# Second attention: keys and queries laid out in memory by part, row and head, keys fetched in three loads

## The chip, the core and the metric

The kernel runs on one core of a Trainium2 chip. Its time is the device time of one execution in microseconds (us). A core has five engines that run their own instruction streams and wait for each other by semaphores: TensorE (PE, matmuls, with PEld for its weight loads), VectorE (DVE), ScalarE (ACT), GpSimd (POOL) and SyncE (SP), which here only issues DMAs. The DMAs are carried out by 16 DMA engines.

## The reference

Two layers act on x, 128 sequences of 64 tokens with 128 numbers each. Each layer is an attention followed by a mixture of experts. The change touches the second layer's attention alone:

```
q = x @ Wq.T + bq;  k = ctx @ Wk.T + bk;  v = ctx @ Wv.T + bv     # 16 heads of 8 numbers
scores = (q . k  +  q . pos_k[t, s]) / sqrt(8)                    # for each of 64 x 64 pairs t, s
scores = where(mask == 0, lowest, scores);  attn = softmax(scores), 0 where masked
out = (attn . v  +  attn . pos_v[t, s]) @ Wo.T + bo;  x = x + out
```

## The kernel before, in words

The program runs its phases one after the other: first attention with routing, first experts, second attention (`phase_c`), second experts. In `phase_c` the 8192 tokens are worked in 16 tiles of 512 tokens (8 sequences), on all engines in the same order of tiles: `slots` writes out the first tile and the last three, and between them runs a loop whose body holds two tiles. In each tile TensorE works 8 groups of scores; work for the next tile (its keys, queries and mask) and for the tile before (its weighted sums and its output) is written in between these groups.

Scores need more precision than a bf16 matmul gives. So each fp32 key and query is split into three bf16 parts, and six products of parts are summed (`TERMS`): the contraction has six blocks of 16 rows, 96 partitions in all, and the block of term t holds on the key side the part `TERMS[t][1]` and on the query side the part `TERMS[t][0]`. Two heads share a block of 16 rows (8 numbers each); there are 8 pairs of heads (HP), and the sources have 128 partitions, 8 pairs by 16 rows (DP).

Keys and queries are made with 128 partitions (`k_p`, `q_p`: 128 partitions, 3 parts, 1024 or 512 columns of bf16). To bring them from (pair, row) on the partitions to row on the partitions with the pairs one behind the other, SP writes them to memory and reads them back, in `spread` (L1164 to L1177), one tile ahead. It works the keys first and then the queries, and of each first part 0 and then parts 1 and 2 together: it waits for the part (`qk_p1` or `qk_p3`), stores it to `k_scratch` or `q_scratch` (L1171), waits until it is stored, and issues one load for each term that uses it (L1177) into `k_ops` or `q_ops`, double-buffered by `par`. In memory a part lies as it did in SBUF: 128 rows, each a pair and a row, of 2 KB for keys and 1 KB for queries. A load takes 16 partitions with 8 runs each.

What orders the work around this: part 0 of the keys is made by VectorE (`first_part`, L1391), the rest by GpSimd (L1150) and part 2 by GpSimd (`third_part`, L1155), behind which GpSimd issues the gathers of the tile after next. TensorE starts a tile at L1649 with waits for all key loads, all query loads and the mask; the first matmul behind them is L1528. In group 2 of a tile it works the weighted sums of the tile before (`attend`, L1616, and `position_values`, L1604, 256 matmuls of one line) and then the transposes (L1575) of the next tile's normalised rows `xn` (made by VectorE at L1372). From these come ScalarE's and VectorE's copies, then the next tile's queries and their parts.

Of the kernel before, what the change touches and what calls it, by code (L numbers as in the profile page):

```python
# [10 lines left out]
F32, F32R, BF16, I32 = mybir.dt.float32, mybir.dt.float32r, mybir.dt.bfloat16, mybir.dt.int32  # L11
# [5 lines left out]
P = 128  # L17
# [4 lines left out]
W = TPS * P  # L22
# [157 lines left out]
def since(i, n):  # L180

    return not isinstance(i, int) or i >= n
# [797 lines left out]
HP = H // 2  # L980
DP = 2 * HD
# [3 lines left out]
MASKED, FLOOR = -1e30, -1e29  # L985
TERMS = ((0, 0), (0, 1), (0, 2), (1, 0), (1, 1), (2, 0))
KT = len(TERMS) * DP
QK_SCALE = HD ** -0.5
VW = 4 * DP
SQ = 2 * DP  # L990
# [2 lines left out]
class AttentionConstants:  # L993


    def __init__(self, nc, ctx):
# [7 lines left out]
        self.pick = sb("pick", [P, QB, P], BF16)  # L1004
        self.posk = sb("posk", [KT, S, 2, S], BF16)
        self.posv = sb("posv", [P, (2 * S + 1) * DP])
# [67 lines left out]
def phase_c(nc, g):  # L1074
# [4 lines left out]
    with ExitStack() as ctx:  # L1079
# [3 lines left out]

        ps_s, ps_t, ps_m, ps_o, ps_z = bank[0:4], bank[4], bank[5], bank[6], bank[7]

        q_scratch = nc.dram_tensor("c_q_parts", [3, P, W], BF16).ap()
        k_scratch = nc.dram_tensor("c_k_parts", [3, P, 2 * W], BF16).ap()

        w_f, w_h, w_l, bq, bk_h, head_f = g.k.w_f, g.k.w_h, g.k.w_l, g.k.bq, g.k.bk_h, g.k.head_f
        eye, eye2, pick, posk, posv, v, tiny = g.k.eye, g.k.eye2, g.k.pick, g.k.posk, g.k.posv, g.k.v, g.k.tiny  # L1090
# [12 lines left out]
        q_p, k_p = sb("q_p", [P, 3, W], BF16), sb("k_p", [P, 3, BPS * 2 * S], BF16)  # L1103
        q_ops = sb("q_ops", [KT, 2, HP, BPS // 2, S, 2], BF16)
        k_ops = sb("k_ops", [KT, 2, HP, BPS * 2 * S], BF16)
        sc = sb("sc", [P, 2, 512])
# [12 lines left out]
        m = dict(zip(names, map(sem, names)))  # L1119

        def slots(eng, body, tail):


            body(0, 0, True, False)
            with eng.Fori(0, NS // 2 - 2) as j:
                for u in range(2):
                    body(2 * j + 1 + u, 1 - u, False, False)
            for s in range(NS - 3, NS):
                body(s, s % 2, False, s == NS - 1)
            tail()  # L1130
# [5 lines left out]
        def behind(s, i, d, first):  # L1136

            if i >= d:
                return [(s, i - d)]
            return [] if first else [(s - 1, GROUPS + i - d)]  # L1140
# [16 lines left out]
        with nc.Block() as block:  # L1157
            @block.sync
            def _(sp):
                def load_inputs(n, par):  # L1160
                    sp.dma_start(ctx_f[:, par, :], g.d["ctxT"][:, bass.ds(n * W, W)]).then_inc(m["ctx_loaded"], 16)
                    sp.dma_start(mask_i[:], g.d["maskT"][:, bass.ds(n * W, W)]).then_inc(m["mask_loaded"], 16)

                def spread(n, par):  # L1164

                    for i, x, store in ((1, k_p, k_scratch), (0, q_p, q_scratch)):
                        stored, loaded = (m["q_stored"], m["q_loaded"]) if i == 0 else (m["k_stored"], m["k_loaded"])
                        for j, (ready, parts) in enumerate((("qk_p1", range(0, 1)), ("qk_p3", range(1, 3)))):
                            sp.wait_ge(m[ready], 2 * n + 2 - i)
                            some = slice(parts.start, parts.stop)  # L1170
                            sp.dma_start(store[some].rearrange("i p n -> p i n"), x[:, some, :]).then_inc(stored, 16)  # L1171
                            sp.wait_ge(stored, 16 * (2 * n + j + 1))
                            for t, term in enumerate(TERMS):
                                if term[i] in parts:
                                    to = (q_ops[t * DP:(t + 1) * DP, par, :, :, :, :].rearrange("k h b t c -> k h (b t c)"),
                                          k_ops[t * DP:(t + 1) * DP, par, :, :])[i]
                                    sp.dma_start(to, store[term[i]].rearrange("(hp c) n -> c hp n", c=DP)).then_inc(loaded, 16)  # L1177

                load_inputs(0, 0)
                spread(0, 0)  # L1180

                def body(s, par, first, last):
                    if last:
                        return
                    sp.wait_ge(m["v_done"], s + 1)
                    sp.wait_ge(m["mask_ready"], s + 1)
                    load_inputs(s + 1, 1 - par)
                    spread(s + 1, 1 - par)

                slots(sp, body, lambda: None)  # L1190
# [39 lines left out]
            def _(act):  # L1230
# [40 lines left out]
                def exponentials(s, i):  # L1271
                    b, t = i // (S // QT) * QB, i % (S // QT) * QT
                    act.wait_ge(m["ind_done"], GROUPS * s + i + 1)
                    act.activation(prob[:, :, b // 2:(b + QB) // 2, t:t + QT, :].rearrange("p h b t c -> p b h (t c)"),  # L1274
                                   ps_s[i % 4][:].rearrange("p (b h n) -> p b h n", b=QB // 2, h=HP), ACT.Exp, scale=QK_SCALE
                                   ).then_inc(m["bank_free"], 1)
# [63 lines left out]
            def _(dve):  # L1340
# [45 lines left out]
                def first_part(n, i):  # L1386
                    f = (q_f[:], k_f[:].rearrange("p b h s -> p (b h s)"))[i]
                    dve.wait_ge(m[("q_ready", "k_ready")[i]], n + 1)
                    if since(n, 1):
                        dve.wait_ge(m[("q_stored", "k_stored")[i]], 32 * n)  # L1390
                    dve.tensor_copy((q_p, k_p)[i][:, 0, :], f).then_inc(m["qk_p1"], 1)  # L1391

                def second_part(n, i):
# [128 lines left out]
            def _(pe):  # L1522
# [60 lines left out]
                def keys(n):  # L1583
                    pe.wait_ge(m["ctx_lo"], n + 1)
                    product3(pe, ps_z[:], w_h[:, 1, :], w_l[:, 1, :], ctx_h[:], ctx_l[:], True, True
                             ).then_inc(m["k_done"], 1)
# [49 lines left out]
                def all_weights(n):  # L1636

                    pe.wait_ge(m["bank_free"], 4 + GROUPS * (n + 1))
# [6 lines left out]
                def body(s, par, first, last):  # L1645
                    n = s - 1
                    for i in range(GROUPS):
                        if i == 0:
                            pe.wait_ge(m["k_loaded"], 16 * len(TERMS) * (s + 1))  # L1649
                            pe.wait_ge(m["q_loaded"], 16 * len(TERMS) * (s + 1))  # L1650
                            pe.wait_ge(m["mask_ready"], s + 1)
                        scores(s, par, i)
                        for group in behind(s, i, 2, first):
                            max_transpose(*group)
                        position_scores(s, par, i)
                        if not last and i == LAG + 1:
                            pe.wait_ge(m["xT_lo"], s + 2)
                        for group in behind(s, i, 1, first):
                            score_transposes(*group)
                        if not last:  # L1660
                            if i == 1:
                                if first:
                                    pe.wait_ge(m["q_ready"], 1)
                                else:
                                    pe.wait_ge(m["res_done"], s)
                                keys(s + 1)
                        if not first and i == LAG:
                            all_weights(n)
                            attend(n, 0)
                            if last:  # L1670
                                pe.wait_ge(m["res_done"], s)
                            else:
                                pe.wait_ge(m["k_ready"], s + 2)
                            position_values(n)
                        if not last and i == LAG:
                            pe.wait_ge(m["max_done"], GROUPS * s + LAG)
                            x_transposes(s + 1)
                        if i == LAG + 1:
                            if not last:
                                if first:  # L1680
                                    pe.wait_ge(m["k_ready"], 2)
                                else:
                                    pe.wait_ge(m["pos_ready"], n + 1)
                                queries(s + 1)
                            if not first:
                                second_half(n)
                        if i == LAG + 2:
                            if last:
                                pe.wait_ge(m["pos_ready"], n + 1)
                            else:  # L1690
                                pe.wait_ge(m["q_ready"], s + 2)
                            values(s, par)
                        if not first and i == LAG + 5:
                            pe.wait_ge(m["v_ready"], s + 1)
                            output(n)
                        for group in behind(s, i, 2, first):
                            subtract_max(*group)
# [468 lines left out]
```

## Time and profile before

| | |
|---|---|
| median of 3 runs | 1881.9 us (1871.88 to 1885.44) |
| the profiled execution | 1888.4 us |
| its span, from first to last instruction | 1886.7 us |
| TensorE busy | 1514.0 us, 80% of the span |
| VectorE, ScalarE, GpSimd busy | 1229.9, 785.9, 442.3 us |
| second attention, from the first to the last scores and sums | about 679 to 1441 us |

The profile gives, for each engine, the time in which it carried out instructions, and for each idle stretch the instruction before which it stood idle and what ended it, as far as the trace names it. "Issue" stands for idle time that ended with nothing the profile knows. DMA issues stand under SP with the time at which they were issued, not when they moved data; DMA queues have rows of their own.

### The profile page before, as it was taken

To read this page: it belongs to the slowest core of one execution; us is meant where nothing else is said; L and a number is where in the kernel's file an instruction comes from. 1 tells how busy PE (TensorE), PEld (TensorE's weight loads), DVE (VectorE), ACT (ScalarE), POOL (GpSimd) and SP (SyncE) were. 2 spreads that over 40 slices of the span, in tenths; PEclk is the share of its full clock that TensorE was granted. 3 is DMA by queue.
4 is the path that set the end of the run, shared out by engine and by line. 5 is a ranking of instruction groups with operands and counts; after the bars stand their busy time and mean duration, and the time that the engine had idled before them with its cause. 6 is when DMAs were issued, how large, how long until landed. Compare 5 with 4: busy or idle time off the path is not lost. (4 is left out here: it accounts for less than half of the span.)

```text
span 1886.7 us, 54510 instructions
## 1 busy us (share of the span) xinstructions
PE 1514.0 (80%) x20702; PEld 1191.7 (63%) x20703; DVE 1229.9 (65%) x3814; ACT 785.9 (42%) x1451; POOL 442.3 (23%) x457
## 2 busy tenths in 40 slices
PE   5899996679999447777787777777785699999998
PEld 4777775579999436666676666566674355555554
DVE  3777776546666446767686777777765655566654
ACT  3555554233333124444354444444442344444443
POOL 1345545700000253333333333224200000000000
PEclk9999997799999768878788878888887799999999
DMA  2222221452222366555454645455520100000000
GB/s 85 66 78 69 77 77 37 118 66 70 70 70 70 84 110 109 99 90 102 86 102 91 103 86 103 82 100 102 85 45 2 32 6 11 11 11 11 11 11 17
DMA packets 126846, 125.10 MB, mean 66 GB/s; under 512 B 14324, under 2 KB 97268, under 8 KB 126536
## 3 DMA queue, kind: packets, MB, share of 16 engines
q1 hardware_dynamic: 108968, 99.06, 25.6%
q0 software_dynamic: 9248, 19.25, 4.6%
q10 hardware_dynamic: 8448, 4.20, 0.8%
q8 instruction: 134, 2.20, 0.6%
q14 instruction: 48, 0.39, 0.1%
HBM read 79.25 MB, written 43.19 MB: 65 GB/s over the span
## 5 line engine op out<-in xcount | busy, mean ns | idle before, releaser
L2034 PE MATMUL d_bank<-d_prod,d_w_f 128*128 128x512 f32 x320 | 175.0, 629 | 10.6 <-DVE d_prod L1943 9.5
L1535 PEld LDWEIGHTS c_bank<-c_q_ops,c_k_ops 96*128 96x128 bf16 x4096 | 129.5, 99 | 62.6 <-issue 52.2
L1535 PE MATMUL c_bank<-c_q_ops,c_k_ops 96*128 96x16 bf16 x4096 | 130.9, 180 | 38.5 <-issue 38.4
L1426 DVE TENSOR_TENSOR c_att<-c_bank,c_pos 32x64 f32<-32x64 f32 x512 | 127.9, 250 | 47.4 <-PE c_bank L1616 23.6
L1814 ACT ACTIVATE d_hid<-d_bank 128x512 f32<-128x512 f32 x160 | 95.0, 594 | 146.3 <-PE d_bank L2027 127.4
L1269 ACT ACTIVATE c_sc<-c_bank 128x512 f32<-128x512 f32 x128 | 76.4, 597 | 186.0 <-PE c_bank L1544 185.8
L1946 DVE TENSOR_TENSOR d_prod<-d_hid,d_bank 128x512 f32<-128x512 f32 x128 | 87.5, 684 | 96.2 <-ACT d_hid L1814 96.2
L971 PE MATMUL e_bank<-w_w,e_hT 128*128 x1152 | 140.5, 275 | 0.2 <-DVE e_hT L928 0.2
L928 DVE TENSOR_SCALAR e_hT<-e_bank,w_b 128x256 f32<-128x256 f32 x288 | 119.3, 477 | 32.6 <-PE e_bank L48 32.6
L46 PE MATMUL d_bank<-d_xT_h,d_w_h 128*128 128x512 f32 x192 | 140.5, 732 | 0.0
L971 PEld LDWEIGHTS e_bank<-w_w,e_hT 128*128 128x128 f32 x1152 | 135.1, 192 | 0.4 <-issue 0.4
L350 POOL DMA_INDIRECT x_slots<-a_xr,a_slot_i x128 | 126.2, 986 | 36.8 <-issue 34.9
L1204 POOL DMA_INDIRECT c_y<-y_slots,c_slot_i x128 | 124.3, 971 | 42.5 <-issue 41.0
L1401 DVE TENSOR_REDUCE c_tmax<-c_bank 128x8 f32<-128x512 f32 x128 | 87.4, 683 | 57.9 <-PE c_bank L1554 57.8
L907 ACT ACTIVATE e_xT_h<-e_bank 128x256 fp32r<-128x256 f32 x72 | 27.7, 385 | 198.4 <-PE e_bank L952 198.4
L1528 PE MATMUL c_bank<-k_mask,k_eye 128*128 128x512 bf16 x128 | 59.1, 462 | 49.5 <-issue 46.9
L1554 PE MATMUL c_bank<-ident,c_sc 128*128 128x128 f32 x512 | 97.5, 322 | 0.0
L1274 ACT ACTIVATE c_prob<-c_bank 128x512 f32<-128x512 f32 x128 | 76.3, 596 | 44.0 <-PE c_bank L1568 40.4
L1604 PE MATMUL c_bank<-c_prob,k_posv 128*32 128x32 f32 x4096 | 52.5, 212 | 52.0 <-issue 51.6
L1616 PEld LDWEIGHTS c_bank<-c_prob,k_v 128*64 128x64 f32 x2048 | 75.8, 158 | 24.1 <-DVE c_att L1426 18.6
L1616 PE MATMUL c_bank<-c_prob,k_v 128*64 128x64 f32 x2048 | 80.4, 244 | 12.2 <-DVE c_att L1426 11.3
L46 PE MATMUL e_bank<-e_xT_h,e_w_now 128*128 128x256 f32 x288 | 88.7, 308 | 0.0
(353 smaller groups left out, 3706.2 us busy)
## 6 DMA issues: line engine op xcount, KB each, us to landing
c_k_ops<-c_k_parts SPq DMA_DIRECT2D x96, 256.0 KB
c_q_ops<-c_q_parts SPq DMA_DIRECT2D x96, 128.0 KB, 3.7
e_xs<-x_slots SPq DMA_DIRECT2D x72, 128.0 KB, 2.1
y_slots<-e_y SPq DMA_DIRECT2D x72, 128.0 KB, 1.8
c_k_parts<-c_k_p SPq DMA_DIRECT2D x16, 512.0 KB
a_ctx_f<-in_ctxT SPq DMA_DIRECT2D x16, 256.0 KB, 2.9
x<-in_x SPq DMA_DIRECT2D x16, 256.0 KB, 3.1
w_w<-in_w SPq DMA_DIRECT2D x16, 256.0 KB
```

What stands on the lines that cost most here:

```text
L46: pe.matmul(out, st_h, mv_h, start=first, stop=False)
L350: pool.indirect_dma_start(g.x_slots, bass.IndirectOffsetOnAxis(ap=slot_i[:, par, t, i:i + 1], axis=0), xr[:, par, t, :], None).then_inc(se ...
L928: ins = dve.tensor_scalar(hT[:, par, c, :], ps_h[par][c // 2][:, c % 2 * SL:(c % 2 + 1) * SL], b1[:, bass.ds(e * FC + c, 1)], 0.0, ALU.add ...
L971: ins = pe.matmul(ps_y[1 - par][:, half * D:(half + 1) * D], hT[:, 1 - par, c, half * P:(half + 1) * P], w2[:, bass.ds(e * (FC * D) + c * ...
L1204: pool.indirect_dma_start(y[:, t, i, :], None, g.y_slots, bass.IndirectOffsetOnAxis(ap=slot_i[:, t, i:i + 1], axis=0)).then_inc(m["fetched ...
L1426: ins = dve.tensor_tensor(att[k * SQ:(k + 1) * SQ, bs, t], out[:, k // 2, :, t], pos[u * SQ:(u + 1) * SQ, :, k, bs].rearrange("p t b -> p ...
L1535: pe.matmul(out[:, b // 2, h, :, b % 2], k_ops[:, par, h, bb * 2 * S:(bb + 1) * 2 * S], q_ops[:, par, h, bb // 2, t0:t0 + QT, bb % 2], sta ...
L1554: ins = pe.transpose(ps_t[:, c * P:(c + 1) * P], sc[:, i % 2, c * P:(c + 1) * P], g.ident[:])
L1616: ins = pe.matmul(ps_o[rows, at:at + S], v[:, bb, h, :], prob[:, h, bb // 2, :, bb % 2], start=b == 0 and h in (0, 2), stop=h % 2 == 1, sk ...
L1814: act.activation(hid[:, u % 2, :], ps_h[u % 2][:], ACT.Tanh if u < SC else ACT.Gelu, scale=0.5 if u < SC else 1.0).then_inc(m["hid_ready"], 1)
L1946: dve.tensor_tensor(prod[:, b, :], hid[:, b, :], ps_a[b][:], ALU.mult).then_inc(m["prod_ready"], 1)
L2034: pe.matmul(ps_out[par][:], w_f[:, at:at + D], prod[:, b, :], start=u == 0, stop=u == UNITS - 1).then_inc(m["prod_free"], 1)
```

## The change

The copies in memory get the order part, row, pair of heads, columns, so that one row of a block of 16 is one contiguous run over all pairs: 16 KB for keys, 8 KB for queries. A store (`store_part`) moves one part and puts the 128 partitions in their places; there are three stores for the keys and three for the queries. The loads are one run per partition. For the keys, the parts that the terms use in order are 0, 1, 2, 0, 1, 0, so that blocks 0 to 2, 3 and 4, and 5 are each consecutive parts in memory: three loads of 48, 32 and 16 partitions (`KEY_ROWS`). They are issued after all three parts are stored, and the stores after all three are made (`qk_p3`). The queries keep their two steps and six loads.

```diff
+KEY_ROWS = ((0, 3), (3, 2), (5, 1))
...
-        q_scratch = nc.dram_tensor("c_q_parts", [3, P, W], BF16).ap()
-        k_scratch = nc.dram_tensor("c_k_parts", [3, P, 2 * W], BF16).ap()
+        q_scratch = nc.dram_tensor("c_q_parts", [3, DP, HP, W], BF16).ap()
+        k_scratch = nc.dram_tensor("c_k_parts", [3, DP, HP, 2 * W], BF16).ap()
...
+                def store_part(store, x, i, stored):
+
+                    sp.dma_start(store[i].rearrange("c h n -> h c n"), x[:, i, :]).then_inc(stored, 16)
+
+                def spread_keys(n, par):
+
+                    sp.wait_ge(m["qk_p3"], 2 * n + 1)
+                    for i in range(3):
+                        store_part(k_scratch, k_p, i, m["k_stored"])
+                    sp.wait_ge(m["k_stored"], 48 * (n + 1))
+                    for at, parts in KEY_ROWS:
+                        sp.dma_start(k_ops[at * DP:(at + parts) * DP, par, :, :].rearrange("k h n -> k (h n)"),
+                                     k_scratch[0:parts].rearrange("i c h n -> (i c) (h n)")).then_inc(m["k_loaded"], 16)
+
+                def spread_queries(n, par):
+
+                    for j, (ready, parts) in enumerate((("qk_p1", range(0, 1)), ("qk_p3", range(1, 3)))):
+                        sp.wait_ge(m[ready], 2 * n + 2)
+                        for i in parts:
+                            store_part(q_scratch, q_p, i, m["q_stored"])
+                        sp.wait_ge(m["q_stored"], 16 * (3 * n + parts.stop))
+                        for t, term in enumerate(TERMS):
+                            if term[0] in parts:
+                                sp.dma_start(q_ops[t * DP:(t + 1) * DP, par, :, :, :, :].rearrange("k h b t c -> k (h b t c)"),
+                                             q_scratch[term[0]].rearrange("c h n -> c (h n)")).then_inc(m["q_loaded"], 16)
+
                 def spread(n, par):
-
-                    for i, x, store in ((1, k_p, k_scratch), (0, q_p, q_scratch)):
...
+                    spread_keys(n, par)
+                    spread_queries(n, par)
...
-                        dve.wait_ge(m[("q_stored", "k_stored")[i]], 32 * n)
+                        dve.wait_ge(m[("q_stored", "k_stored")[i]], 48 * n)
...
-                            pe.wait_ge(m["k_loaded"], 16 * len(TERMS) * (s + 1))
+                            pe.wait_ge(m["k_loaded"], 16 * len(KEY_ROWS) * (s + 1))
```

On SP, the engine that issues the DMAs, this is the first tile's piece of the program before: two loads of inputs, then a store and its three loads four times over (c_k_p and c_q_p are the parts in SBUF, c_k_parts and c_q_parts the copies in memory, c_k_ops and c_q_ops the operands; the shape is that of the destination).

```order
L1161 DMA c_ctx_f<-in_ctxT 128x512
L1162 DMA c_mask_i<-in_maskT 64x512
L1171 DMA c_k_parts<-c_k_p 128x1024
L1177 DMA c_k_ops<-c_k_parts 16x8x1024 x3
L1171 DMA c_k_parts<-c_k_p 128x2x1024
L1177 DMA c_k_ops<-c_k_parts 16x8x1024 x3
L1171 DMA c_q_parts<-c_q_p 128x512
L1177 DMA c_q_ops<-c_q_parts 16x8x512 x3
L1171 DMA c_q_parts<-c_q_p 128x2x512
L1177 DMA c_q_ops<-c_q_parts 16x8x512 x3
```

A load of keys goes out between the two stores of keys. The same piece of SP's program in the changed kernel:

```order
L1162 DMA c_ctx_f<-in_ctxT 128x512
L1163 DMA c_mask_i<-in_maskT 64x512
L1167 DMA c_k_parts<-c_k_p 8x16x1024 x3
L1176 DMA c_k_ops<-c_k_parts 48x8192
L1176 DMA c_k_ops<-c_k_parts 32x8192
L1176 DMA c_k_ops<-c_k_parts 16x8192
L1167 DMA c_q_parts<-c_q_p 8x16x512
L1188 DMA c_q_ops<-c_q_parts 16x4096 x3
L1167 DMA c_q_parts<-c_q_p 8x16x512 x2
L1188 DMA c_q_ops<-c_q_parts 16x4096 x3
```

All key stores now stand ahead of all key loads, and the first of them stands behind the wait for the third part; the queries' second step has two stores ahead of its loads, and a store's destination has 8 and not 128 outermost.

## Rows read from the trace of the kernel before

**Rows 1.** Waits of TensorE, 679 to 1441 us: us in total, times, longest.

```profile
PE c_bank L1604 <- issue: 49.8, 15, 5.7
PE c_bank L1528 <- issue: 46.9, 13, 13.8
PE c_bank L1535 <- issue: 38.4, 27, 2.6
```

**Rows 2.** Timeline of SP, 850 to 912 us: start, us, what was issued.

```profile
857.14 1.25 SPq L1177 DMA_DIRECT2D c_q_ops<-c_q_parts  x3
...
871.60 0.34 SPq L1171 DMA_DIRECT2D c_k_parts<-c_k_p  x1
873.64 1.27 SPq L1177 DMA_DIRECT2D c_k_ops<-c_k_parts  x3
877.79 0.38 SPq L1171 DMA_DIRECT2D c_k_parts<-c_k_p  x1
...
891.63 0.34 SPq L1171 DMA_DIRECT2D c_q_parts<-c_q_p  x1
...
900.32 0.38 SPq L1171 DMA_DIRECT2D c_q_parts<-c_q_p  x1
904.50 1.25 SPq L1177 DMA_DIRECT2D c_q_ops<-c_q_parts  x3
```

**Rows 3.** Timeline of TensorE, two starts of tiles; in brackets the idle time before.

```profile
862.16 0.39 PE L1528 MATMUL c_bank<-k_mask,k_eye 128*128 128x512 bf16 x1 [1.63 <-ACT c_prob L1274]
...
911.42 0.39 PE L1528 MATMUL c_bank<-k_mask,k_eye 128*128 128x512 bf16 x1 [4.04 <-issue]
```

**Rows 4.** View of the tile c_q_ops: from a load's issue to its landing.

```profile
DMA to landing us min/median/max: 2.8/3.7/4.5
```

**Rows 5.** DMA, 868 to 895 us: busy tenths in 40 slices; code's queue (packets, MB, share).

```profile
DMA  0000004603999999999997136999999999525001
...
q8 instruction: 4, 0.07, 1.2%
```

**Rows 6.** Timeline of TensorE at L1604, three tiles.

```profile
881.57 1.86 PE L1604 MATMUL c_bank<-c_prob,k_posv 128*32 128x32 f32 x106 [5.66 <-issue]
...
975.35 1.73 PE L1604 MATMUL c_bank<-c_prob,k_posv 128*32 128x32 f32 x106 [2.35 <-issue]
...
1402.86 0.99 PE L1604 MATMUL c_bank<-c_prob,k_posv 128*32 128x32 f32 x81 [1.92 <-issue]
```

**Rows 7.** Timelines of VectorE (L1372) and TensorE (L1575), three tiles.

```profile
781.86 1.12 DVE L1372 TENSOR_SCALAR c_xn<-x,c_mv,c_rstd 128x128 f32 x4
784.20 1.12 PE L1575 MATMUL c_bank<-ident,c_xn 128*128 128x128 f32 x4
...
878.96 1.12 DVE L1372 TENSOR_SCALAR c_xn<-x,c_mv,c_rstd 128x128 f32 x4
883.36 1.12 PE L1575 MATMUL c_bank<-ident,c_xn 128*128 128x128 f32 x4
...
1362.25 1.12 DVE L1372 TENSOR_SCALAR c_xn<-x,c_mv,c_rstd 128x128 f32<-128x128 f32 x4
1364.20 1.12 PE L1575 MATMUL c_bank<-ident,c_xn 128*128 128x128 f32 x4
```

**Rows 8.** Busy time by engine in two tiles: stretch, its length, the engines.

```profile
862.16:911.42 49.26, 34.46 (x876) 29.65 (x877) 35.49 (x107) 21.44 (x41) 15.87 (x14) 0.90 0.51 94
960.19:1006.39 46.20, 35.30 (x879) 30.20 (x877) 37.66 (x111) 22.00 (x42) 15.97 (x14) 0.89 0.58 100
```

**Rows 9.** DMA, 871.9 to 873.6 us, one key store: packets, MB, share.

```profile
q1 hardware_dynamic: 144, 0.26, 41.1%
```

**Rows 10.** DMA, 874.6 to 881 us, key loads.

```profile
DMA packets 500, 0.94 MB, mean 147 GB/s; under 512 B 47, under 2 KB 47, under 8 KB 499
```

**Rows 11.** DMA, 900.3 to 904.4 us, the second query store.

```profile
q1 hardware_dynamic: 272, 0.26, 19.5%
```

**Rows 12.** DMA, 0 to 17 us, the loads of the setup.

```profile
DMA packets 1016, 0.53 MB, mean 31 GB/s; under 512 B 372, under 2 KB 884, under 8 KB 1016
```

More of the change, by code:

```diff
@@ L1162, in load_inputs @@
                     sp.dma_start(mask_i[:], g.d["maskT"][:, bass.ds(n * W, W)]).then_inc(m["mask_loaded"], 16)
-                def spread(n, par):
-                    for i, x, store in ((1, k_p, k_scratch), (0, q_p, q_scratch)):
[L1167 to L1177, printed above, removed]
```

## The prediction

> **What bounds the kernel now.** I read the waits of TensorE in the stage of the second attention first, then one tile of it on SP and on TensorE, then the times at which the next tile's transposes start. The profiled execution took 1888.4 us, 0.35% above the median of the runs shown, 1881.9 us; the sum is made against 1888.4, and 6.5 us come off at the end.
>
> The stage fills 679 to 1441 us, 16 tiles of some 48 us. Most of what TensorE loses in it stands beside the word "issue", beside nothing that the profile can name: 49.8 us ahead of L1604, 46.9 ahead of L1528, 38.4 ahead of L1535 [rows 1]. The first two are different things.
>
> *L1528* opens a tile and waits for the loads of keys and queries. For the tile that starts at 862.16 us the three query loads were issued from 857.14 us on, the last at about 858.0 [rows 2, 3]. The profile puts the 1.63 us of idle time ahead of that start down to ScalarE, but a query load lands 2.8 to 4.5 us after its issue [rows 4], and that is when the tile begins. Of the 16 starts ten look like this, 4.2 us or less after the last query load's issue: the queries end the wait. The other five, each the first half of the loop's body, come 5.6 to 7.5 us after it; the start at 911.42, with loads issued from 904.50 on, is one [rows 2, 3]. There something else holds TensorE, and the queries have about 2 us to spare. The keys never end the wait: their transfers make the two busy stretches between 874 and 892 us [rows 5], 19 us ahead of that start.
>
> *L1604* is in the midst of 256 like matmuls of one line, with no wait between them. TensorE stops after 150 of them and goes on 5.66 us later; in the last tile, which loads nothing for a next one, it stops for 1.92 us [rows 6]. The trace has a queue of its own for instructions, 4 transfers of some 16 KB between 868 and 895 us [rows 5]. I read the stop as a wait for code, and the surplus of 3.7 us as that transfer being held up by the first three key loads, issued from 873.64 us, just before the stop at 875.9 [rows 2, 6].
>
> The surplus matters because the next tile's chain runs through it: behind L1604 stand the transposes of the normalised rows (L1575), then the queries, their parts, stores and loads, and the next start. The rows were ready at 880.08 us (878.96 plus 1.12), the transposes began at 883.36: 3.3 us lost [rows 7]. Eight tiles lose like this, the first 1.2 us (781.86 plus 1.12, against 784.20), the last 0.8 (1362.25 plus 1.12, against 1364.20) [rows 7]; three of them lose about 3 and five about 1, together 14, of which 0.15 each is the ordinary hand-over: 13 us. That the loss reaches the end of a tile is seen in two tiles: with the stop at 5.66 us a tile took 49.26 us, with a stop of 2.35 us the one after next took 46.20 [rows 6, 8].
>
> **The change part by part.**
>
> *Keys later, in one go: 13 us gained.* No key transfer is issued before the third part is ready, in the tile shown at 877.79 and no longer at 871.60 us [rows 2], after TensorE has come to its stop. I take the stop at the 1.92 us of the last tile, and 13 us come back; no more, since the rows of L1372 are late next. Bounds: nothing, if the surplus has another cause, and 13.
>
> *Keys landing: nothing.* From 877.79 on there are three stores of 256 KB and then loads of 768, 512 and 256 KB. One such store took 41.1% of 1.7 us of 16 engines [rows 9], 0.7 us; with the 2 us from a store's issue to its load's (871.60 to 873.64 [rows 2]), and two more stores and issues, the loads are issued some 5 us later, at 883. They carry 1.57 MB. At the 147 GB/s of the first stretch of loads [rows 10] that takes 10.7 us; at the pace of the store alone, 4.2. So the keys land between 888 and 895 us. The cover is the time to the start at 911; if it were gone, each us would cost some 15 us over the stage. The first query part's store, issued at 891.63 [rows 2], can queue behind the loads for up to 4 us. It and its loads still have until the second query store at 900.32, and that is some 8 us: nothing, at most 1 us per tile.
>
> *Query stores on the path: 11 us lost.* Parts 2 and 3 leave in two DMAs. Issue: 0.38 us before [rows 2], about 0.75 for two with their gap, 0.35 more. Transfer: 256 pieces of 1 KB took 19.5% of 4.1 us of 16 engines [rows 11], 0.8 us on all of them. The new store has 8 heads outermost, the old one 128 partitions, and how far a transfer spreads follows its rows: nine loads of the setup, seven of 128 rows and two of 2 rows, left 1016 packets [rows 12]; 900 are data, and the 116 left are seven times 16 and two times 2, an end mark for each engine used. So the bounds are 0 (16 engines as before) and 0.8 us more (8 engines), and I take 0.75, as the loads of 2 rows are the nearest row. That is 1.1 us in each of the ten starts that the queries end, 11 us; in the other five the time to spare hides it.
> The Trainium skill, DMA: Bandwidth & Descriptors, section Rules for kernel authors, says that an outermost dimension under 16 confines a whole DMA to at most that many engines, which speaks against this part of the change; without it the sum would be some 7 us lower.
>
> *Query loads: nothing.* Each load is 16 pieces of 8 KB where it was 128 of 1 KB, the same bytes into the same 16 partitions, three issues as before. Bounds: 0.4 us less per start, as 24 small pieces of 0.05 us on an engine become three long ones; or 1.2 us more, if a long piece must be over before the next load begins: the key stretch of about 7 us for 768 KB [rows 5] makes 1.2 us for each 128 KB, 3.6 us for three, where they now need some 2.4. I take zero, near the middle.
>
> *SP's queue.* SP now waits for the key stores before any key load. Behind that wait stand the query stores, which are due 8 us or more later: nothing.
>
> Sum: 1888.4 - 13 + 11 = 1886.4, less 6.5 for the median: **1880 us**, no change that can be told from none; about 1% is what a measurement of this kernel can tell.
>
> **The rivals.**
>
> *Faster, 1852 us (0.22).* A key load now lands in 48 or 32 partitions, not in 16. That the engines moved 147 GB/s while they were busy throughout, and 375 GB/s in a store alone (0.26 MB in 0.7 us) [rows 9, 10], says that loads into 16 partitions hold each other up. If the new ones don't, code is held up less often, ahead of L1535 too: a third of its 38.4 us [rows 1] is 13. With the 13 of L1604, query loads at 0.4 us less (4 us) and stores that stay on 16 engines and cost nothing it is 1888.4 - 13 - 13 - 4 - 6.5 = 1852. Against it: the loads still fall on those later matmuls, as the second set does today.
> The Trainium skill, SBUF — State Buffer, section Door 1: The DMA port swizzle, puts 16 neighbouring partitions on 4 of 16 ports and the first 48 on 8; by an estimate from its map the six loads' 14.4 us of a tile would become 9.6.
>
> *Slower, 1906 us (0.2).* The wait for code moves. A DMA engine now gets up to 96 KB of keys at once, in pieces of 16 KB, where it had 48 KB in pieces of 2 KB. If code queues behind those, the surplus of 3.7 us comes back at the next transfer of code, ahead of L1535 some 7 us later, in up to 14 tiles: 52 us, and half of it is 26. 1888.4 - 13 + 11 + 26 - 6.5 = 1906. It decides from 1.5 us per tile on.
>
> *The stop stays (0.05), 1893 us:* if code was late by itself at L1604, only the longer stores are left: 1888.4 + 11 - 6.5.
>
> **How the numbers follow.** The forecast has 0.53, with a range of its own from 1868 (query loads and stores at their lower bounds) to 1892 (query loads 1.2 us longer in ten starts). The range from 1852 to 1906 reaches to the two rivals' prices and leaves out about 2 in 10, their farther halves. Faster by over 1%, under 1863: the first rival, 0.21. Slower by over 1%, above 1901: the second, and a little of the forecast's own bounds, 0.22. Between: 0.57.
>
> **What would show it.** Right: the stop in L1604 near 2 us in all tiles; L1575 waiting for c_xn in nearly every tile; about 1 us more from the second query store to its loads. Wrong: idle time ahead of L1535 over 50 us (the second rival) or under 28 (the first); a start later than 4.5 us after the last query load's issue in the ten tiles (long pieces wait for each other); keys that end the wait at L1528.

## The result and the profile after

The changed kernel takes 1913.55 us, the median of 4 runs (1905.71 to 1918.93), against 1881.45 us for 4 runs of the kernel before: a ratio of 1.0175, with an interval from 1.0119 to 1.0231. It is slower; 1880 us and no change was the forecast, and the time lies above the range. Its profiled execution took 1909.74 us. Each ratio, here and below, is to runs of the kernel before that were taken alongside; their medians lie between 1873.2 and 1881.5 us.

Three things of the page first: busy time (share of the span, instructions), DMA packets, and two key loads (number, KB each, median us from issue to landing).

```profile
PE 1514.5 (79%) x20702; PEld 1194.6 (63%) x20703; DVE 1233.9 (65%) x3814; ACT 784.5 (41%) x1451; POOL 442.9 (23%) x457
...
DMA packets 104318, 125.10 MB, mean 66 GB/s; under 512 B 13300, under 2 KB 83956, under 8 KB 100936
...
c_k_ops<-c_k_parts SPq DMA_DIRECT2D x16, 768.0 KB, 8.2
...
c_k_ops<-c_k_parts SPq DMA_DIRECT2D x16, 512.0 KB, 10.9
```

TensorE works as long as before (1514.0 us there), on the same instructions; against that execution all of the loss is idle time. A second profile of the kernel before, shown further down, has 1505.6 us of work at a granted clock of 0.897 (here 0.885): against that one 8.9 of 37.6 us are work. Before, 14324 packets were under 512 B; now there are 1024 fewer, 64 per tile. Three loads fewer with 16 end marks each are 48 of them; four stores of 16 became six stores, and if each leaves 8, that is the other 16. So the new stores do run on 8 engines.

TensorE's waits in the second attention, 679 to 1470 us (us in total, times, longest), to be held against [rows 1]; L1620, L1544, L1551 and L1591 are L1604, L1528, L1535 and L1575 of before:

```profile
PE c_bank L1544 <- DMA c_q_ops<-c_q_parts: 47.4, 12, 11.4
PE c_bank L1591 <- DVE c_xn L1388: 37.6, 15, 8.6
...
PE c_bank L1620 <- issue: 25.2, 16, 2.0
...
PE c_bank L1551 <- issue: 21.0, 12, 3.2
PE c_bank L1544 <- issue: 11.2, 3, 4.6
```

The stops fell: L1604 from 49.8 to 25.2 us, 2.0 at most, and L1535 from 38.4 to 21.0. The transposes now wait for `c_xn`, as they would if nothing else held them. Yet the kernel is slower, and the lines at L1544 say where: tiles start on the query loads. Before, the same wait stood under "issue" (46.9 us, of which 13.8 is the first tile's [rows 1]) and under ScalarE:

```profile
PE c_bank L1528 <- ACT c_prob L1274: 2.6, 2, 1.6
```

So the fifteen later starts waited 36 us before, and 59 us now (47.4 and 11.2). One tile, from the timelines of SP, GpSimd and TensorE (start, us, instruction; in brackets idle time before), to be held against [rows 2, 3]:

```profile
837.33 1.94 SPq L1167 DMA_DIRECT2D c_k_parts<-c_k_p  x3
844.85 1.25 SPq L1176 DMA_DIRECT2D c_k_ops<-c_k_parts  x3
847.84 0.58 SPq L1167 DMA_DIRECT2D c_q_parts<-c_q_p  x1
858.74 1.23 SPq L1188 DMA_DIRECT2D c_q_ops<-c_q_parts  x3
860.01 1.21 SPq L1167 DMA_DIRECT2D c_q_parts<-c_q_p  x2
864.15 1.24 SPq L1188 DMA_DIRECT2D c_q_ops<-c_q_parts  x3
```
```profile
855.34 1.16 POOL L1156 TENSOR_TENSOR c_q_p<-c_q_f,c_q_p 128x512 bf16<-128x512 f32 x1 [6.29 <-DVE c_q_p L1412]
```
```profile
869.03 0.39 PE L1544 MATMUL c_bank<-k_mask,k_eye 128*128 128x512 bf16 x1 [2.40 <-DMA c_q_ops<-c_q_parts]
```

Read it from the middle. The first query part's store goes out at 847.84, and its loads at 858.74: it took 10.9 us to be done. In the tile of [rows 2] it took 2.3, from 891.63 us to this line of the kernel before:

```profile
893.96 1.26 SPq L1177 DMA_DIRECT2D c_q_ops<-c_q_parts  x3
```

That tile is the quickest of its fifteen, though. Over the ten tiles of the table below the mean was 4.7 us in that execution and 5.5 in the second profile, and it is 10.8 now. SP stands in that wait, and behind it in SP's order is the second query step. GpSimd finishes the third query part at 856.50; its store leaves only at 860.01. That is 3.5 us late, its loads follow 4.1 us later, and the tile begins 4 us after the last of them.

What the first store waited for stands in two DMA views of the same tile: the key loads (KB, us from issue to landing, of 836 to 870 us), and the traffic of 846.5 to 856.5 us (packets, MB, share of 16 engines):

```profile
c_k_ops<-c_k_parts SPq DMA_DIRECT2D x1, 768.0 KB, 8.8
...
c_k_ops<-c_k_parts SPq DMA_DIRECT2D x1, 512.0 KB, 11.9
...
c_k_ops<-c_k_parts SPq DMA_DIRECT2D x1, 256.0 KB, 13.9
```
```profile
DMA packets 202, 1.64 MB, mean 164 GB/s; under 512 B 70, under 2 KB 83, under 8 KB 109
...
q1 hardware_dynamic: 146, 1.54, 90.9%
```

For ten us the engines do little but keys, which keep them 91% busy, with 164 GB/s in all; the small store ends when they end. In the tile of [rows 5] the keys went in two halves with a gap between them, and the query store came after both.

The same reading for the kernels, those of the experiments included, as means over the making of ten tiles (the fourth to the thirteenth). The second column is when the third query part is ready, from the start of the tile in which it is made; then what its store is held, the store until its loads are issued, and from there to the next start. These four add up to the tile. The last column is from the first start of a tile to the sixteenth.

| kernel | part ready | held | store to loads | loads to start | tile | 15 tiles |
|---|---|---|---|---|---|---|
| before, profile shown | 38.67 | 0.03 | 3.54 | 6.26 | 48.50 | 709.5 |
| before, again | 37.72 | 0.03 | 4.06 | 6.01 | 47.82 | 695.2 |
| after | 36.98 | 2.65 | 4.51 | 5.27 | 49.41 | 734.4 |
| two steps | 40.30 | 0.02 | 3.53 | 6.02 | 49.87 | 727.0 |
| one go, old layout | 37.42 | 3.53 | 4.26 | 5.37 | 50.58 | 738.4 |
| queries old | 36.47 | 4.05 | 4.17 | 5.18 | 49.87 | 739.4 |
| keys old | 38.59 | 0.03 | 3.42 | 6.43 | 48.47 | 702.2 |
| short key loads | 37.03 | 0.03 | 3.50 | 6.31 | 46.87 | 691.0 |
| blocks reordered | 36.76 | 1.24 | 4.35 | 5.37 | 47.72 | 705.6 |
| early store, reordered, queries old | 37.73 | 0.37 | 4.05 | 5.84 | 47.99 | 701.9 |
| first query step on ACT | 37.28 | 0.03 | 4.08 | 7.54 | 48.93 | 717.7 |
| the same, reordered | 36.72 | 0.03 | 4.46 | 6.48 | 47.69 | 699.8 |
| two steps, short runs | 38.86 | 0.16 | 3.89 | 5.98 | 48.90 | 716.8 |
| before, key stores on 8 | 39.36 | 0.20 | 4.08 | 5.81 | 49.45 | 722.5 |

In the changed kernel the queries are made 0.7 to 1.7 us sooner, and then lose 2.6 us held and 0.5 to 1.0 us in their own transfer; 1.0 to 0.7 us of it was time to spare at the start. That is 0.9 us per tile more than in the profile before, 1.6 more than in its second profile. The ten tiles carry only 9 and 16 of the 25 and 39 us by which the stage is longer; the other five carry the rest, and in the same way. Summed over all 15, against the first profile and the second: held 41 us more in both, store to loads 14 and 10 more, part ready 19 and 4 less, loads to start 10 and 8 less.

### The profile page after: what moved, and what is told of

It reads as the page before. It is cut to its first block and busy times, and to the rows that moved or that the text cites. A ratio compares the mean times of both kernels' runs of the same rounds, so it can differ in the third digit from the quotient of the medians.

```text
span 1908.0 us, 54524 instructions
## 1 busy us (share of the span) xinstructions
PE 1514.5 (79%) x20702; PEld 1194.6 (63%) x20703; DVE 1233.9 (65%) x3814; ACT 784.5 (41%) x1451; POOL 442.9 (23%) x457
## 5 line engine op out<-in xcount | busy, mean ns | idle before, releaser
L1551 PEld LDWEIGHTS c_bank<-c_q_ops,c_k_ops 96*128 96x128 bf16 x4096 | 130.5, 100 | 46.1 <-issue 37.8
L1551 PE MATMUL c_bank<-c_q_ops,c_k_ops 96*128 96x16 bf16 x4096 | 130.1, 182 | 21.0 <-issue 21.0
L1544 PE MATMUL c_bank<-k_mask,k_eye 128*128 128x512 bf16 x128 | 62.8, 490 | 77.8 <-DMA c_q_ops<-c_q_parts 47.4
L1570 PE MATMUL c_bank<-ident,c_sc 128*128 128x128 f32 x512 | 103.1, 336 | 0.0
L1309 ACT ACTIVATE c_den<-c_bank,k_tiny 32x256 f32<-32x256 f32 x128 | 60.5, 472 | 69.3 <-PE c_bank L1632 67.8
## 6 DMA issues: line engine op xcount, KB each, us to landing
c_k_ops<-c_k_parts SPq DMA_DIRECT2D x16, 512.0 KB, 10.9
```

What stands on the lines that cost most here:

```text
L1551: pe.matmul(out[:, b // 2, h, :, b % 2], k_ops[:, par, h, bb * 2 * S:(bb + 1) * 2 * S], q_ops[:, par, h, bb // 2, t0:t0 + QT, bb % 2], sta ...
L1570: ins = pe.transpose(ps_t[:, c * P:(c + 1) * P], sc[:, i % 2, c * P:(c + 1) * P], g.ident[:])
```

## The experiments

The theory (Q): the keys' transfers have become one block right ahead of the first query store, which queues behind it and, through SP's order, holds the second query step. Its rival (L): the new layout itself, with longer pieces or fewer engines, costs the time.

**Two steps.** The new layout, with the keys in two steps and six loads as before.

```diff
-                    sp.wait_ge(m["qk_p3"], 2 * n + 1)
-                    for i in range(3):
...
+                    for ready, parts in (("qk_p1", range(0, 1)), ("qk_p3", range(1, 3))):
+                        sp.wait_ge(m[ready], 2 * n + 1)
...
+                            if term[1] in parts:
+                                sp.dma_start(k_ops[t * DP:(t + 1) * DP, par, :, :].rearrange("k h n -> k (h n)"),
+                                             k_scratch[term[1]].rearrange("c h n -> c (h n)")).then_inc(m["k_loaded"], 16)
```

> The new layout in memory and its long runs stay, but the keys go out in two steps again: part 0 is stored and loaded as soon as it is made, parts 1 and 2 later, six loads of 16 partitions. Theory Q (the queue: all key loads at once stand right ahead of the first query store, which lands some 11 us after its issue, and SP waits for it in order, so the second query step is late): the first query store lands within 3 to 6 us again, the stop at L1604 is back at some 3 us on average, and the time is 1880 to 1892 us, before plus at most 1 us in ten starts for the query stores. Theory L (the layout itself: stores on 8 engines and long runs make the query path longer): at least 1903 us.

Measured: 1904.81 us (1902.98 to 1908.33), ratio 1.0154 [1.0121, 1.0187]. The layout costs something without the one go: Q alone is refuted as the whole story. But it costs in another place: the store is held 0.02 us, and the third query part is ready late, at 40.30. TensorE's waits and timeline at L1553, which is L1535 of before, show why:

```profile
PE c_bank L1553 <- issue: 66.1, 19, 4.8
```
```profile
894.66 0.70 PE L1553 MATMUL c_bank<-c_q_ops,c_k_ops 96*128 96x16 bf16 x20 [4.43 <-issue]
```

This looks like the prediction's "Slower" rival, a stop of TensorE while key loads run, in a kernel that is not the change: 66 us here, 21.0 in the change. That the stop is a wait for code is read from its place, not shown.

**One go with the old layout.** Keys in one store and six loads after the third part, all shapes as before.

```diff
+                    sp.dma_start(k_scratch.rearrange("i p n -> p i n"), k_p[:]).then_inc(m["k_stored"], 16)
+                    sp.wait_ge(m["k_stored"], 16 * (n + 1))
+                    for t, term in enumerate(TERMS):
+                        sp.dma_start(k_ops[t * DP:(t + 1) * DP, par, :, :],
+                                     k_scratch[term[1]].rearrange("(hp c) n -> c hp n", c=DP)).then_inc(m["k_loaded"], 16)
```

> The old layout in memory, with the keys in one go: one store of all three parts after the third is made, then six loads of 16 partitions with 8 runs each. Theory Q: as slow as the change or slower, 1905 to 1925 us, with the first query store waiting 8 us or more. Theory L: without the new layout the gain at L1604 is left alone, 1865 to 1875 us.

Measured: 1912.46 us (1903.74 to 1915.83), ratio 1.0179 [1.0141, 1.0218]. The one go alone costs as much as the whole change. One tile on SP:

```profile
838.42 0.38 SPq L1167 DMA_DIRECT2D c_k_parts<-c_k_p  x1
843.53 2.68 SPq L1170 DMA_DIRECT2D c_k_ops<-c_k_parts  x6
849.30 0.34 SPq L1175 DMA_DIRECT2D c_q_parts<-c_q_p  x1
861.35 1.25 SPq L1179 DMA_DIRECT2D c_q_ops<-c_q_parts  x3
```

Its store is done 5.1 us after its issue, not 7.5, but six loads into 16 partitions last longer, and the query store is again 12 us on its way.

**Queries old, and keys old.** Each half of the change without the other: first the queries' stores and loads as before with the keys as changed, then the reverse.

```diff
+                        some = slice(parts.start, parts.stop)
+                        sp.dma_start(q_scratch[some].rearrange("i p n -> p i n"), q_p[:, some, :]).then_inc(m["q_stored"], 16)
```

> Keys as in the change, queries with the old layout, stores and loads. Theory Q: the queue stays, only the second query step gets shorter by some 1 us, 1893 to 1905 us. Theory L: near the time before or under it, 1870 to 1887 us, since the query path is the old one.

Measured: 1912.89 us (1907.26 to 1915.18), ratio 1.0187 [1.0153, 1.0221], above what either theory gave.

```diff
+                        sp.dma_start(k_scratch[some].rearrange("i p n -> p i n"), k_p[:, some, :]).then_inc(m["k_stored"], 16)
...
+                                sp.dma_start(k_ops[t * DP:(t + 1) * DP, par, :, :],
+                                             k_scratch[term[1]].rearrange("(hp c) n -> c hp n", c=DP)).then_inc(m["k_loaded"], 16)
```

> Keys as before, queries with the new layout. Theory Q: only the query stores cost, up to 1 us in the ten starts that the queries end, 1874 to 1886 us. Theory L (the layout makes the query path longer): 1890 us or more.

Measured: 1872.78 us (1862.89 to 1890.05), ratio 0.9979 [0.9947, 1.001], a little under what theory Q gave. The keys are the whole loss. The new query stores and loads cost nothing that shows: their store to loads is 3.42 us where it was 3.54.

**Short key loads.** The change, with 64 columns of each key load from the third tile on; later tiles' scores then come from keys of other tiles.

```diff
+                    some = HP * 2 * W if isinstance(n, int) and n < 2 else 64
...
+                        sp.dma_start(k_ops[at * DP:(at + parts) * DP, par, :, :].rearrange("k h n -> k (h n)")[:, 0:some],
+                                     k_scratch[0:parts].rearrange("i c h n -> (i c) (h n)")[:, 0:some]).then_inc(m["k_loaded"], 16)
```

> The change, but from the third tile on the three key loads fetch 64 columns of each partition and not 8192, so the scores of those tiles are made from other tiles' keys. All stores, waits and issues stay. Theory Q: with nothing in the queue the first query store lands in 3 us, the gain at L1604 shows, and the time is 1862 to 1878 us. Theory L: 1900 us or more, as the stores and the query loads are the same.

Measured: 1869.62 us (1858.31 to 1877.02), ratio 0.9975 [0.995, 1.0001]. With the bytes gone, so is the loss: the first query store is done in 2.7 us, and nothing is held. It is also a bound: free key loads would bring this design some 0.25%, and the interval just holds 1.

**Blocks reordered.** Loads of 32, 48 and 16 partitions in place of 48, 32 and 16; the same bytes.

```diff
-TERMS = ((0, 0), (0, 1), (0, 2), (1, 0), (1, 1), (2, 0))
+TERMS = ((1, 0), (1, 1), (0, 0), (0, 1), (0, 2), (2, 0))
-KEY_ROWS = ((0, 3), (3, 2), (5, 1))
+KEY_ROWS = ((0, 2), (2, 3), (5, 1))
```

> The change with the six blocks in another order, so that the key loads take partitions 0 to 31, 32 to 79 and 80 to 95 (512, 768 and 256 KB). Same bytes, stores and issues. Theory P (loads are held up by their partitions: 16 neighbours share 4 ways into the memory, and partitions 0 to 15 and 32 to 47 share the same ones, so that the 48-partition load has a double share to carry): the three key loads take some 7 us of transfer where they took 10, the first query store lands 2 to 3 us sooner, and the time is 1885 to 1900 us. Rival (the time of the loads goes by their bytes or pieces): unchanged, 1905 to 1920 us.

Measured: 1883.01 us (1878.41 to 1897.49), ratio 1.0044 [1.002, 1.0067], 2 us under theory P's range. Most of the loss goes away with the new order of the blocks. The page's two loads (median us to landing):

```profile
c_k_ops<-c_k_parts SPq DMA_DIRECT2D x16, 768.0 KB, 9.8
...
c_k_ops<-c_k_parts SPq DMA_DIRECT2D x16, 512.0 KB, 5.5
```

The second load to land takes 9.8 us instead of 10.9. By the means the keys land 1.3 us sooner and the first query loads go out 1.7 us sooner, and the hold falls from 2.65 to 1.24 us. So bytes alone don't set the pace. Whether the partitions do or the order of the sizes (512 KB now goes first) these runs don't separate. The edit moves the query loads to other partitions too, but their own time, from loads to start, hardly changes (5.37 us, and 5.27). The Trainium skill, SBUF — State Buffer, section Door 1: The DMA port swizzle, puts partitions 0 to 15 and 32 to 47 on the same ports; that this order of loads matters is in line with it, though the sum per port is the same in both orders.

**Part 0 stored early, blocks reordered, queries old.** The first key store again leaves when its part is ready.

```diff
-                    sp.wait_ge(m["qk_p3"], 2 * n + 1)
+                    for ready, some in (("qk_p1", (0,)), ("qk_p3", (1, 2))):
+                        sp.wait_ge(m[ready], 2 * n + 1)
```

> The change with three edits that each shorten the queue: part 0 of the keys is stored as soon as it is made (loads stay in one go), the blocks in the order that spreads the loads, and the queries with the old layout. Theory Q (queue in front of the first query store): the key loads end some 4 us earlier, so the second query step is hardly held, 1866 to 1882 us. Rival (the wait for code or the layout is what costs): 1895 us or more.

Measured: 1878.76 us (1874.87 to 1882.3), ratio 1.0004 [0.9989, 1.0019]. With the key loads issued at 22.79 us of the tile instead of 24.77, the hold is 0.37 us and the loss is gone, as Q expected.

**First query step on ScalarE's queue**, so that SP is free for the second; alone, and with the blocks reordered.

```diff
+        def first_queries_store(eng, n):
+            eng.wait_ge(m["qk_p1"], 2 * n + 2)
+            eng.dma_start(q_scratch[0].rearrange("c h n -> h c n"), q_p[:, 0, :]).then_inc(m["q1_stored"], 16)
...
+                        if not last and i == LAG + 1:
+                            first_queries_store(act, s + 1)
+                        if not last and i == LAG + 2:
+                            first_queries_load(act, s + 1, 1 - par)
```

> The change with the first query step (store and three loads of part 0) issued by ScalarE on its own DMA queue and not by SP. All transfers are the same and share the same 16 DMA engines. Theory Q (the first query step stands behind the key loads in SP's queue, and SP waits for it in order, which holds the second step by 2.6 us and lengthens its store by 1): the second query store goes out at once when its part is ready, and the time is 1870 to 1888 us. Rival (the engines themselves are full with keys, whatever queue the store stands in): the second store is still late or the second step slow, 1900 us or more.

Measured: 1894.68 us (1891.82 to 1896.2), ratio 1.0102 [1.0079, 1.0124], between the two. SP's hold is gone (0.03 us), but the wait is not. ScalarE's timeline, and the traffic by queue of 893 to 896, 896 to 899 and 900 to 902 us (SP's queue is q1, ScalarE's q10):

```profile
892.83 0.59 ACTq L1160 DMA_DIRECT2D c_q_parts<-c_q_p  x1
...
903.77 1.25 ACTq L1166 DMA_DIRECT2D c_q_ops<-c_q_parts  x3
905.14 0.60 ACT L1298 ACTIVATE c_sc<-c_bank 128x512 f32<-128x512 f32 x1 [5.83 <-issue]
```
```profile
q1 hardware_dynamic: 25, 0.34, 84.0%
...
q1 hardware_dynamic: 48, 0.52, 93.9%
q0 software_dynamic: 6, 0.02, 4.0%
...
q10 hardware_dynamic: 80, 0.08, 24.6%
```

The store is issued at 892.83 us on a queue of its own, and q10 moves nothing until after 900 us, some 7.5 us later, when the last of the keys' pieces have begun, while the gathers' queue, q0, gets a few pieces in; then ScalarE stands in the wait that SP stood in. So the order within one queue is not all that holds the store. The Trainium skill, DMA: Bandwidth & Descriptors, section Queues, rings and completion order, has an engine take turns between the rows of queues and drain a whole packet of descriptors, typically 9 to 17, from one before it turns to the next. The rows here show turns for q0 and none for q10 while the keys' pieces, six to an engine (96 pieces on 16 engines), were being taken up; whether these six were one such packet no run shows.

> The same, with the blocks in the order that spreads the key loads over more ways into the memory. Theory Q: a little under the run before, 1862 to 1880 us. Rival: as the reordered run alone, 1883 us or more.

Measured: 1878.6 us (1875.24 to 1890.93), ratio 1.0036 [1.0005, 1.0067]. The time lies in theory Q's range, but only because the kernel before was faster alongside, at 1874.5 us; by the ratio it is no better than the reordered blocks alone (1.0044), as the rival had it.

**Two steps with short runs.** The two steps once more, rows of the copy 64 B apart, so that a load's pieces are 2 KB again, with the stores still 8 outermost.

```diff
-        k_scratch = nc.dram_tensor("c_k_parts", [3, DP, HP, 2 * W], BF16).ap()
+        k_scratch = nc.dram_tensor("c_k_parts", [3, DP, HP, 2 * W + 32], BF16).ap()
```

> The keys in two steps with the new layout as in the run with two steps, but each run of the layout in memory is 2 KB with a gap of 64 bytes behind it, so that a load is 128 pieces of 2 KB again and not 16 of 16 KB. Stores, bytes, places and times of issue stay. Theory P16 (pieces of 16 KB hold the transfers of code up for longer): idle time ahead of the scores' matmuls (66 us with long pieces, 38 before) falls back to about 40 us, 1875 to 1890 us. Rival (the stores on 8 engines make the loads go out some 2 us later, into other transfers of code): idle time there stays above 58 us, 1898 to 1910 us.

Measured: 1897.41 us (1891.55 to 1904.21), ratio 1.0103 [1.0069, 1.0137], between the two. The stops ahead of L1553 fall from 66.1 to 45.9 us:

```profile
PE c_bank L1553 <- issue: 45.9, 19, 4.4
```

So long pieces make some 0.5% of the two steps' 1.5%, though the two intervals overlap. The 45.9 us don't explain the 1.0% that is left, as keys old loses nothing and has as much at this line:

```profile
PE c_bank L1553 <- issue: 44.8, 24, 3.4
```

That leaves the stores on 8 engines.

**Before, with key stores on 8 engines.** The kernel before, its copy of the keys with a 64 B gap after each 16 rows, so that a store has 8 outermost; parts 1 and 2 then take two stores.

```diff
-        k_scratch = nc.dram_tensor("c_k_parts", [3, P, 2 * W], BF16).ap()
+        k_scratch = nc.dram_tensor("c_k_parts", [3, HP, DP * 2 * W + 32], BF16).ap()
...
+                        for i in parts:
+                            sp.dma_start(rows[i], k_p[:, i, :]).then_inc(m["k_stored"], 16)
```

> The kernel before, with one edit: in memory, 64 bytes are left free behind each 16 rows of the keys, so that a store of keys has 8 and not 128 outermost, and parts 1 and 2 are stored by two DMAs. The loads are the same 128 pieces of 2 KB, in two steps; the queries are untouched. Theory S (the key stores on 8 engines are a part of the loss: the first store takes 4.5 us to its loads and not 2, the second set of loads goes out some 4 us later and runs into the first query store and into code): 1888 to 1900 us, with the first query loads 2 us later. Rival (the stores cost nothing, what is left of the loss in the two-step runs comes from the order of the rows in memory): 1868 to 1880 us.

Measured: 1902.11 us (1891.85 to 1919.18), ratio 1.0147 [1.0077, 1.0217]. The stores alone, 8 engines and one store more per tile, cost about what the two steps cost, a little over theory S's range. One tile on SP, and TensorE's wait at L1542, which is L1535 of before:

```profile
876.76 0.62 SPq L1170 DMA_DIRECT2D c_k_parts<-c_k_p  x1
881.43 1.25 SPq L1174 DMA_DIRECT2D c_k_ops<-c_k_parts  x3
882.95 1.21 SPq L1170 DMA_DIRECT2D c_k_parts<-c_k_p  x2
894.03 1.26 SPq L1174 DMA_DIRECT2D c_k_ops<-c_k_parts  x3
```
```profile
PE c_bank L1542 <- issue: 55.2, 19, 4.2
```

From a store's issue to its loads' it is 4.7 us, where it was 2.0 [rows 2]; the second pair takes 11.1 us, right behind the first loads, where the second store before took 5.5 (877.79 to 883.31). TensorE's stops at that line are 55 us. The two profiles of the kernel before have 38.4 and 32.5 (below) and keys old 44.8: 17, 23 and 10 us less, where the stage is 13, 27 and 20 us shorter. So the stops are a good part of it, not surely all.

**The kernel before, again.** No edit, one more profiled execution, to see which of the stops of [rows 1, 6, 7] are always there.

> The kernel before, for a second profile: the first was of an execution 0.35 to 0.8% above its median. If the 13 us that the transposes lost behind the stop at L1604 belong to the kernel, they are there again, 10 us or more; if they belong to that execution, 6 us or less.

It took 1872.13 us. TensorE's waits, 679 to 1470 us:

```profile
PE c_bank L1604 <- issue: 41.8, 16, 5.3
PE c_bank L1528 <- issue: 39.3, 11, 13.7
PE c_bank L1535 <- issue: 32.5, 24, 3.0
```

The transposes come late behind `c_xn` in four tiles (2.8 us at most, 5.2 in all) and not in eight (13): the 13 us belonged to that one execution.

## Why the prediction was wrong

*Keys later, in one go: right in kind.* The stop in L1604 fell to 2.0 us at most, and the transposes wait for `c_xn` in every tile that has it to wait for. The price was read from one execution. Over all 15 tiles the third query part is ready 19 us sooner than in that one, and 4 us sooner than in the second. The direct loss behind L1604 was 13 us in the first and 5.2 in the second. And since the sum began at an execution 6.5 us above the median, some of what it gained was in those 6.5 us, which were then taken off again.

*Keys landing, "nothing": the step that failed.* Its numbers were off one after the other. Three stores were given 5 us until the loads' issue; on 8 engines it was 7.5 in the tile shown and 7.9 in the mean. The loads were given 4.2 to 10.7 us; the last landed 13.9 us after its issue. And the query store was to queue up to 4 us; from its issue to its loads' it took 10.9 us in the tile shown, 10.8 in the mean, 5 to 6 more than the 4.7 and 5.5 of before. The cover was too small for that. The prediction gave the first query step some 8 us, all the time between its two stores in the one tile that it read, and that tile's first store was the quickest of fifteen. By the end of the issue of its loads, 5.1 us of the 8 were left in that tile, and in the mean of the kernel before only 2.9 and 2.4. So 2.6 us of the longer store reach the second one, where nothing was forecast. The prediction priced the loss of cover for the keys' start, not for this step. The 8 engines stood in its next paragraph, as a price for the query stores, and were not carried over to the key stores, which have the same shape and twice the bytes.

*Query stores on the path, 11 us: not paid.* The 8 engines were right, by the end marks. In keys old the same stores and loads gave 0.9979 of the time, and putting the old ones back under the changed keys gained nothing (1.0187): the second store was then held 4.05 us instead of 2.65. In the change the store to its loads did take 0.5 to 1.0 us more, but it does not in keys old, with the same form of store, so I put it down to the crowd around it, not to its own form.
The Trainium skill, DMA: Bandwidth & Descriptors, section Rules for kernel authors, confines a DMA with an outermost dimension under 16 to at most that many engines. The trace agrees, by its 1024 end marks fewer; the price fell on the key stores (1.0147).

*Query loads, nothing:* right, by keys old. *SP's queue, nothing:* wrong for the reason above; SP's waits in order are how a late first query store becomes a late second one.

*The rivals.* "Faster" had one sign come true, the idle time ahead of L1535 under 28 us, and not its time. Loads into 48 and 32 partitions moved 164 GB/s, little over the 147 of [rows 10]. "Slower" forecast 1906 us, near the result, by a mechanism that the change does not have: the stops at L1535 fell. They are a part of what the two-step kernels pay, at 66.1 us with long pieces. None of the signs that the prediction listed as wrong looked at the first query store.

What isn't settled: the costs don't add. One go with the old layout is 1.0179, the new layout in two steps 1.0154, both together 1.0175. I read them as two forms of one thing, key transfers that last longer or lie closer to something that waits: TensorE at L1535 in the one, the query store in the other. That is argued from the columns of the table, not shown. No run has the change with key stores on 16 engines; that one go with such a store costs as much (1.0179) says only that the 8 engines are not needed for the loss. Why a store on another queue waits for the keys isn't settled either. No version was clearly faster than the kernel before; the best that keeps all its loads, keys old, has an interval that holds 1.

## What to carry to other kernels

When transfers are gathered into one block, price the block by what queues behind it on the DMA engines and behind the issuing engine's next wait, not by the slack of its own consumer. Count the outermost dimension of every store and load that takes a new shape, and let a finding on one of them speak for all. Read a cover over all tiles, not from one: here the tile read had 5.1 us of it, the mean 2.9. Before a stop is taken out of a sum as gain, look at it in a second execution.

## What was not expected of the hardware

- A store on ScalarE's queue, issued while 16 KB pieces of SP's queue were moving, moved its first piece some 7.5 us later, when the last of these had begun.
- The same three loads with the blocks in another order brought some 1.3% of the kernel's time (1.0175 to 1.0044), with the same bytes moved.
- Pieces of 16 KB were not the gain that their length suggests: 164 GB/s in the block against 147 with pieces of 2 KB, and in the two steps some 0.5% slower than with 2 KB (1.0154 and 1.0103).
- Issuing a store with 8 outermost takes SP 0.58 us, where one with 128 took 0.34 [rows 2].
